# A graph layer on one core: four more row tiles gathered in the node stage, a row-fetched pair in the partial turn, and the last pair multiplied before the last output

## The diff under test

The four tiles of pair (c=3, u=1, r=1) of turns 0 and 1 are gathered raw in the node stage, into the buffers of the transposed sums and of the output, which are free until turn 2; turns 0 and 1 make a second raw pass each. Turn 24 fetches a row pair too, for pair (c=0, u=1, r=1) of the partial turn, which gathers 6 instead of 8 tiles before its last four. The last two half products come ahead of the output of the last pair of row tiles. The iota that shared the output buffer gets a buffer of its own. The numbering of raw passes (`raw_pass`), left out here in most places, follows.

```diff
-        settle_at = out_sb[0:1, :, :].rearrange("p t d -> p (t d)").bitcast(I32)[:, 0:16 * (NBLK + 1)]
+        settle_at = sb("settle_at", [1, 16 * (NBLK + 1)], I32)
+        more_raw = [aT_sb[:].rearrange("p h t n -> p h (t n)"), out_sb[:]]
...
+        def raw_pass(b):
+            return 2 * b if isinstance(b, int) and b < MORE else b + MORE
+
+        def own_raw(b):
+            return lambda t: raw[:, bass.ds(2 * b + t, 1), :].rearrange("p a d -> p (a d)")
...
-                        if not (static and b == NBLK - 1):
-                            fetch_rows(1 - z, 32 * c + 16 * s)
+                        fetch_rows(1 - z, 32 * c + 16 * s)
...
-            for r in range(RAW):
-                pool.indirect_dma_start(out=raw[:, r, :], out_offset=None, in_=x,
+            for r in range(RAW + 2 * MORE):
+                to = raw[:, r, :] if r < RAW else more_raw[(r - RAW) // 2][:, r % 2, :]
+                pool.indirect_dma_start(out=to, out_offset=None, in_=x,
                                         in_offset=bass.IndirectOffsetOnAxis(ap=src_early[:, r:r + 1], axis=0)
...
-                    gather(b, c, 0, 6 if c == 1 and not (isinstance(b, int) and b == 0) else 8)
+                    few = c == 1 and not (isinstance(b, int) and b == 0) or c == 3 and isinstance(b, int) and b < MORE
+                    gather(b, c, 0, 6 if few else 8)
                     gather(b, c, 1, 6 if c == 3 else 8)
             gather_block(0)
-            with pool.Fori(1, NBLK) as b:
+            gather_block(1)
+            with pool.Fori(2, NBLK) as b:
                 gather_block(b)
             pool.wait_ge(idx_staged, IT)
-            gather(NBLK, 0, 0)
+            gather(NBLK, 0, 0, 6)
             pool.wait_ge(msg_ready, 32 * NBLK - 2)
             pool.sem_inc(gather_turn, 1)
...
-                        if not last:
-                            fetch_rows(1 - z, 32 * c + 4 * j)
+                        fetch_rows(1 - z, 32 * c + 4 * j)
                         if (c, j) == (0, 1):
-                            raw_roots(b)
+                            raw_roots(raw_pass(b))
                         if (c, j) == (0, 6):
-                            raw_normalise(b)
+                            raw_normalise(raw_pass(b), own_raw(b))
                         if (c, j) == (0, 7) and done:
                             copy_aT(b)
...
                         if (c, j) == (1, 4):
-                            raw_copy_hT(b)
+                            raw_copy_hT(raw_pass(b))
+                        if (c, j) == (1, 5) and not done:
+                            raw_roots(raw_pass(b) + 1)
+                        if (c, j) == (2, 0) and not done:
+                            raw_normalise(raw_pass(b) + 1, lambda t: more_raw[b][:, t, :])
+                        if (c, j) == (2, 5) and not done:
+                            raw_copy_hT(raw_pass(b) + 1)
...
-                if isinstance(b, int) and b == 0:
-                    return 64 * c + 64
-                return 224 * b + (96 if c == 0 else 64 * c + 64)
+                if isinstance(b, int) and b < MORE:
+                    return 224 * b + (64 * c + 64 if b == 0 and c < 3 else 224 if b == 0 else [64, 96, 160, 192][c])
+                if isinstance(b, int) and b == NBLK:
+                    return 224 * b
+                return 224 * b + (32 if c == 0 else 64 * c)
...
                 if (c, u, r) == (3, 3, 1):
-                    dve.wait_ge(raw_ready, b + 1)
+                    dve.wait_ge(raw_ready, raw_pass(b) + 1)
                     rows = raw[:, bass.ds(2 * b, 2), :]
-                if (c, u, r) == (1, 1, 1) and turn:
+                if (c, u, r) == (3, 1, 1) and isinstance(b, int) and b < MORE:
+                    dve.wait_ge(raw_ready, raw_pass(b) + 2)
+                    rows = more_raw[b]
+                if (c, u, r) == (0 if isinstance(b, int) and b == NBLK else 1, 1, 1) and turn:
                     z, turns = turn
...
                 flush(IT - 1, 1)
-                finish_block(NBLK)
                 dve.wait_ge(seg_done, 2 * k - 2)
                 dve.wait_ge(edge_mm, 2 * k + 2)
                 last_half(2)
                 last_half(3)
+                finish_block(NBLK)
...
+                            if at == (1, 2) and not done:
+                                raw_statistics(raw_pass(b) + 1, lambda t: more_raw[b][:, t, :])
+                            if at == (1, 6) and not done:
+                                raw_scales(raw_pass(b) + 1)
                             if at == (2, 1):
-                                raw_rows(b)
+                                raw_rows(raw_pass(b), raw[:, bass.ds(2 * b, 2), :])
+                            if at == (3, 0) and not done:
+                                raw_rows(raw_pass(b) + 1, more_raw[b])
...
-            dve.wait_ge(raw_landed, 16 * RAW)
+            dve.wait_ge(raw_landed, 16 * (RAW + 2 * MORE))
...
-            edge_block(NBLK, turns=1, quads=2)
+            edge_block(NBLK, (1, NBLK // 2 + 1), turns=1, quads=2)
...
-                            raw_turn(b)
+                            raw_turn(b, raw_pass(b))
                         if (c, j) == (1, 6):
-                            raw_product(b)
+                            raw_product(raw_pass(b))
+                        if (c, j) == (2, 3) and isinstance(b, int) and b < MORE:
+                            raw_turn(b, raw_pass(b) + 1)
+                        if (c, j) == (2, 7) and isinstance(b, int) and b < MORE:
+                            raw_product(raw_pass(b) + 1)
...
-    src_raw = src_cols.reshape(128, blocks + 1, 64)[:, :blocks, 62:64].reshape(128, 2 * blocks)
+    by_turn = src_cols.reshape(128, blocks + 1, 64)
+    src_raw = np.concatenate([by_turn[:, :blocks, 62:64].reshape(128, 2 * blocks),
+                              by_turn[:, 0:2, 54:56].reshape(128, 4)], axis=1)
     src_rows = np.zeros((blocks + 2, 2, 128), src.dtype)
-    src_rows[:blocks] = src_cols.reshape(128, blocks + 1, 64)[:, :blocks, 22:24].transpose(1, 2, 0)
+    src_rows[:blocks] = by_turn[:, :blocks, 22:24].transpose(1, 2, 0)
+    src_rows[blocks] = by_turn[:, blocks, 6:8].T
```

More of the change, by code:

```diff
@@ L38, in gnn_program @@
     RAW = 2 * NBLK
+    MORE = 2
     NCUT = 256
@@ L45, in gnn_program @@
     assert EARLY == NPAIR - 1 and AW >= N + WIN and ZD + 2 * ZA + 2 * ZB == H * AW
-    assert src.shape[1] == 64 * (NBLK + 1) and src_raw.shape[1] == RAW
+    assert src.shape[1] == 64 * (NBLK + 1) and src_raw.shape[1] == RAW + 2 * MORE
     ctx = ExitStack()
@@ L85, in gnn_program @@
         src_all = sb("src_all", [P, 64 * (NBLK + 1)], I32)
-        src_early = sb("src_early", [P, RAW], I32)
+        src_early = sb("src_early", [P, RAW + 2 * MORE], I32)
         src_stage = sb("src_stage", [P, 4, 2 * TPG], I32)
@@ L366, in _ @@
                       allow_small_or_imprecise_dtypes=True).then_inc(iota_set, 1)
-            pool.iota(settle_at, pattern=[[PER, NBLK + 1], [0, 16]], base=-PER, channel_multiplier=0
+            pool.iota(settle_at[:], pattern=[[PER, NBLK + 1], [0, 16]], base=-PER, channel_multiplier=0
                       ).then_inc(consts_set, 1)
@@ L468, in seed, with raw_roots, raw_normalise, raw_copy_hT @@
                 nc.scalar.copy(ps_E[j % 4][0:TE], bias2[0:TE, 1, :, :]).then_inc(seeded, 1)
-            def raw_roots(b):
-                act.wait_ge(raw_moments, b + 1)
+            def raw_roots(n):
+                act.wait_ge(raw_moments, n + 1)
                 nc.scalar.activation(raw_root[:], raw_mv[:, :, 1], ACT.Sqrt, bias=eps_col[:, 0:1]).then_inc(raw_rooted, 1)
[L474 to L477, removed]
+            def raw_normalise(n, rows):
+                act.wait_ge(raw_scaled, n + 1)
+                if not (isinstance(n, int) and n == 0):
+                    act.wait_ge(raw_turned, n)
                 for t in range(2):
-                    last = nc.scalar.activation(raw_h[:, t, :], raw[:, bass.ds(2 * b + t, 1), :].rearrange("p a d -> p (a d)"),
+                    last = nc.scalar.activation(raw_h[:, t, :], rows(t),
                                                 ACT.Relu, bias=raw_shift[:, t:t + 1], scale=raw_scale[:, t:t + 1])
                 last.then_inc(raw_h_ready, 1)
-            def raw_copy_hT(b):
-                act.wait_ge(raw_turned, b + 1)
+            def raw_copy_hT(n):
+                act.wait_ge(raw_turned, n + 1)
                 nc.scalar.copy(hT_sb[:, 0, :, :], ps_B[:].rearrange("p (a n) -> p a n", a=4)).then_inc(raw_hT_ready, 1)
@@ L512, in seed_block @@
                 done = not (isinstance(b, int) and b < 2)
-                last = isinstance(b, int) and b == NBLK - 1
                 act.wait_ge(act_idx_loaded[1 - z], 16 * turns)
                 act.sem_inc(act_idx_seen, 1)
-                if not (isinstance(b, int) and (b == 0 or last)):
+                if not (isinstance(b, int) and (b == 0 or b == NBLK - 1)):
                     load_act_indices(b + 2, z)
```

(46 more changed lines are left out.)

## What the kernel has to compute

```python
h = jnp.maximum(_layernorm(x, axis=-1), 0.0)
node_t = h @ W_node + b_node
edge_t = edge_attr @ W_edge + b_edge
messages = node_t[src] * edge_t
aggregated = segment_sum(messages, dst, num_segments=6250)
out = x + aggregated @ W_out + b_out
```

## Baseline

| what | value |
|---|---|
| median of 3 runs | 1990.32 us |
| profiled execution | 1985.72 us, span 1983.9 us |
| TensorE busy | 1725.9 us (87%) |
| VectorE busy | 952.6 us (48%) |
| GpSimd busy | 1485.1 us (75%) |
| node-table gathers (L385) | 1510, mean 948 ns, idle before them 467.0 us in all |
| VectorE's products (L714) | 755, mean 687 ns, idle before them 598.0 us, of it 542.6 us for gathered rows |
| DMA share, 20 to 60 us and 60 to 80 us | 1.01 and 0.84 |
| granted TensorE clock, mean | 0.942 |

### Profiler output for the unedited kernel

How to read it: one execution, slowest core, us unless ns; L and a number is a source line. 1 busy time by engine, 2 the same in 40 slices (tenths; PEclk the granted TensorE clock), 3 DMA queues, 4 the chain that set the end, 5 groups by cost and what they waited for, 6 DMA issues and landing times.

```text
span 1983.9 us, 48515 instructions
## 1 busy us (share of the span) xinstructions
PE 1725.9 (87%) x10471; PEld 1537.8 (78%) x10471; DVE 952.6 (48%) x2109; ACT 584.7 (29%) x1027; POOL 1485.1 (75%) x1573
## 2 busy tenths in 40 slices
PE   8779888889888888898888898888888988988987
PEld 6668777778777787787777787887777877877876
DVE  6454444445444445445444444444444444444444
ACT  6523223223233232232232232232232232232231
POOL 7677777777777777777777777777777777777775
PEclk9889999998999999998998998999999998999998
DMA  9755556555555655655555555555555555555554
GB/s 307 246 155 175 167 162 183 173 163 183 173 163 172 184 163 172 183 164 172 175 171 172 174 170 174 173 164 181 171 164 173 173 172 173 172 174 172 161 181 128
DMA packets 138066, 348.59 MB, mean 176 GB/s; under 512 B 36231, under 2 KB 57049, under 8 KB 137817
## 3 DMA queue, kind: packets, MB, share of 16 engines
q0 software_dynamic: 75072, 205.10, 35.3%
q1 hardware_dynamic: 50022, 131.88, 20.4%
q10 hardware_dynamic: 12722, 9.46, 1.6%
HBM read 333.45 MB, written 12.85 MB: 175 GB/s over the span
## 4 chain that ended last, share of the span: by engine, by line
POOL 32%; issue 24%; DMA 18%; PE 12%; DVE 6%; DVEq 3%; ACTq 2%; SPq 1%; ACT 1%; POOLq 0%
POOL gathered L385 32%; DMA gathered<-node_table,src_stage 16%; PE ps_A L952 6%; PE ps_E L938 4%; DVE msg L714 4%; ACTq L508 2%; DMA x_ring<-in_x 1%; DVEq L718 1%; PE ps_E L912 1%; SPq L310 0%; DVE stat L582 0%; DMA x_ring<-row_at 0%; DVE aggT L723 0%; ACT ps_E L468 0%; PE ps_B L979 0%
## 5 line engine op out<-in xcount | busy, mean ns | idle before, releaser
L385 POOL DMA_INDIRECT gathered<-node_table,src_stage x1510 | 1432.0, 948 | 467.0 <-issue 430.4
L952 PEld LDWEIGHTS ps_A<-sel,msg 128*128 128x128 f32 x6440 | 884.2, 202 | 349.2 <-DVE msg L714 184.9
L952 PE MATMUL ps_A<-sel,msg 128*128 128x80 f32 x6440 | 886.0, 284 | 235.7 <-DVE msg L714 234.3
L938 PE MATMUL ps_E<-we_sb,e_sb 128*128 128x256 f32 x3224 | 913.8, 408 | 3.8 <-DMA e_sb<-in_edge 2.1
L468 ACT COPY ps_E<-bias 128x512 f32<-128x512 f32 x802 | 472.4, 589 | 1256.5 <-DVE msg L714 970.0
L714 DVE TENSOR_TENSOR msg<-ps_E,gathered 128x512 f32<-128x512 f32 x755 | 518.3, 687 | 598.0 <-DMA gathered<-node_table,src_stage 542.6
L938 PEld LDWEIGHTS ps_E<-we_sb,e_sb 128*128 128x128 f32 x3224 | 587.8, 202 | 57.5 <-ACT ps_E L468 2.9
L723 DVE TENSOR_TENSOR aggT<-aggT,ps_A 128x160 f32 x403 | 129.6, 322 | 278.6 <-PE ps_A L952 206.0
L682 DVE TENSOR_TENSOR sel<-ps_I,rel 128x320 f32<-128x320 f32 x403 | 193.8, 481 | 48.4 <-issue 44.9
L372 POOL DMA_INDIRECT raw<-in_x,src_early x50 | 47.5, 950 | 15.3 <-issue 14.9
L727 DVE COPY src_stage<-src_all 128x16 int32 (+1 forms) x100 | 18.2, 182 | 65.4 <-ACT aT_sb L490 65.4
(11 more groups left out here) (72 smaller groups left out, 270.8 us busy)
## 6 DMA issues: line engine op xcount, KB each, us to landing
e_sb<-in_edge SPq DMA_DIRECT2D x202, 512.0 KB
pair_rows<-node_table SPq DMA_DIRECT2D x1536, 1.0 KB
pair_rows<-node_table ACTq DMA_DIRECT2D x1536, 1.0 KB
x_ring<-node_table SPq DMA_DIRECT2D x1536, 1.0 KB
x_ring<-node_table ACTq DMA_DIRECT2D x1536, 1.0 KB
gathered<-node_table,src_stage POOLq DMA_INDIRECT x1514, 2.9
x_ring<-in_x SPq DMA_DIRECT2D x12, 512.0 KB, 6.3
node_table<-msg SPq DMA_DIRECT2D x24, 256.0 KB, 5.1
```

Source lines behind the costliest of these rows:

```text
L385: pool.indirect_dma_start(out=gathered[:, s, j, :], out_offset=None, in_=node_table, in_offset=bass.IndirectOffsetOnAxis(ap=src_stage[:, c ...
L938: last = nc.tensor.matmul(ps_E[j % 4][0:TE, t, :], e_sb[:, (j // 4) % 2, c * TE:(c + 1) * TE], we_sb[:], start=False, stop=True, skip_grou ...
L952: last = nc.tensor.matmul(ps_A[u % 2][:, h, 0:WIN], msg[0:TE, j % 4, t, h * P:(h + 1) * P], sel[0:TE, u % 2, 2 * r + t, :], start=(r == 0 ...
```

## A guess before measuring

GpSimd, issuing one gather after another about every 1.25 us, was taken to bound the edge stage. The terms -5.0 + 0.8 - 0.1 - 0.9 = -5.2 us gave 1985.1 us, range 1981.5 to 1988.0.

## On the chip

New time over old: 0.9974, so close to no change.

The change takes 1984.97 us (median of 9 runs, 1983.81 to 1986.83) against 1990.13 us for the kernel before, timed between them (9 runs, 1988.82 to 1994.09): ratio 0.9974, 95% interval 0.9964 to 0.9984, so 5.2 us faster, with 3.2 to 7.2 us possible.

What follows compares the result with a forecast made beforehand.

Steps and rivals of the forecast that it cites:

- a gather taken out is worth 1.25 us: Edge stage: each gather taken from GpSimd's row shortens it by 1.25 us; four moved to the node stage give -5.0 us.
- the second raw passes of turns 0 and 1: Turns 0 and 1: TensorE's extra passes, some 2.6 us each, fit its slack.
- the later start costs 0.8 us, 1.5 at most: Node stage: added gathers load busy DMA engines while the first node gather awaits the last table store; charged 0.8 us (0 to 1.5).
- the row pair in the partial turn is worth next to nothing: Partial turn: two gathers fewer free 2.5 us of GpSimd, but TensorE is almost solid there; credited 0.1 us.
- the last products ahead of the output are worth 0.9 us: Kernel end: two additions of 0.69 us leave the last pair's product but precede the last flush; credited 0.9 of 1.4 us.
- The way to slower: Last turn's fetched rows land late, or added raw traffic holds the first gather, 10 us together: 1995 us; slower 0.04.

Runs made afterwards that it cites:

- the first comparison: The whole change timed against the kernel before, in turn with it: 1984.97 us against 1990.13 us, ratio 0.9974.
- the first traces of the two kernels: Profiled executions of the kernel before (1985.72 us) and of the whole change (1984.19 us), taken before the follow-up runs.
- its second trace: Profile of the kernel before, run once more with nothing changed: 1984.86 us.

## Review

### Why the prediction was right, and where its terms were not

The main cause of the gain: four gathers left the row of 1510 that GpSimd issues one behind the other at 1.25 us, which is worth 5.0 us, of which some 2.3 us were lost again because the first gather now starts later; and the end of the kernel became 1.8 us shorter. Between a profiled execution of the kernel before and one of the change, of 1984.86 and 1980.45 us, 2.5 + 1.8 us can be read in the timelines. They are of two chips, on which the kernel before took 1985.18 and 1985.42 us in the median. The forecast of -5.2 us, just short of 0.3%, met the measured -5.2 us (-3.2 to -7.2). That it met it so exactly is luck: two of its terms were too small, one by 1.5 us and one by 0.9 us, and the errors go in opposite directions.

- **That a gather taken out is worth 1.25 us, because GpSimd bounds the edge stage: right.** GpSimd waited for VectorE never longer than 0.3 us before and after, and the distance from one gather to the next stayed at 1.25 us. With the four raw tiles alone, the gathers take 1965.34 - 75.41 = 1889.9 us from the first start to the last, instead of 1967.44 - 72.10 = 1895.3 us: 5.4 us less, four gathers of 1.25 us and a slightly quicker pace. The stage followed: from the first gather to the flush (the addition of sums to the aggregate) behind the first product of the partial turn it took 1886.2 us instead of 1891.3 us. So the second raw passes of turns 0 and 1 cost nothing that shows, as was forecast.

- **That the later start costs 0.8 us, 1.5 at most: mis-sized.** It is 2.1 to 2.7 us. The first gather may start when the whole node table is stored. Its last store was followed by the first gather after 2.80 us; with the four gathers of 128 rows in flight beside it after 4.93 us, with these four alone changed after 5.50 us, and with 16 rows in each of them after 2.64 us. The store itself landed 1.8 us after its issue before, 4.1 us in the change, 4.7 us with these four alone changed, and 1.8 us with 16 rows in each (though there it was also issued later, 2.2 us behind the last of them instead of 0.4 us). The idle time of GpSimd that they fill is free, the DMA engines that they load are not: from 66 to 70 us the DMA share was 0.60 in the kernel before and is 0.86 in the change. The Trainium skill says in "DMA: Bandwidth & Descriptors", section "Queues, rings and completion order", that every DMA engine takes turns between the queues that have work for it. The store that lands after 4.1 us instead of 1.8 us agrees with that, though no run here shows the turns themselves. The prediction saw that the store gates the first gather and that the engines were busy, and still charged 0.8 us without a row for it. It should have read the price from rows: in the kernel before, the 24 larger table stores (256 KB), most of them with raw gathers beside them, took 5.1 us in the median from issue to landing, the last one (128 KB), without them, 1.8 us.

- **That the row pair in the partial turn is worth next to nothing: right.** With it alone the kernel took 1984.82 us against 1985.18 us, ratio 0.9998 (0.9989 to 1.0007). Its last gather started 2.9 us sooner, but from the flush behind the first product of that turn to the flush ahead of the last half products (the last pair's product, made in two halves) it took 8.26 us, and 8.26 us before: TensorE works without a pause there. Nor did the fetched rows come late; their product shows no wait.

- **That the last products ahead of the output are worth 0.9 us: right as far as it went, but only half.** The last flush does come 0.9 us sooner (2.44 instead of 3.30 us after the one before it). But the last store was issued 1.8 us sooner, counted from that earlier flush: the four matmuls behind the last flush took 1.13 us in place of 2.08 us. In the kernel before, the granted clock had already fallen to 0.50 of full speed (1.2 GHz) when they began; with the new order they began while it was still 1.00 (2.4 GHz), and it fell only as the last of them ended. Before, TensorE stood idle twice ahead of them, 1.29 and 1.32 us with one product between; now once, 1.8 us. This second half is no sure gain: of four profiled executions with the new order, one (with 16 rows in each added gather) had the clock fall before them, and they took 2.08 us again. With the order alone changed the kernel took 1984.13 us, ratio 0.9995 (0.9986 to 1.0004), which alone would not show a gain.

- **The way to slower, late fetched rows and a first gather held up, 10 us together: did not come**, but its second half came in small, 2.3 us of it.

So the forecast's -5.0 + 0.8 - 0.1 - 0.9 became -5.0 + 2.3 - 0.0 - 1.8 = -4.5 us in the traces. The timed runs say 5.2 and 5.4 us, with 2 us to either side; whether there is a further part, the runs cannot say.

### What to carry to other kernels

Where one engine issues work without a pause, each piece taken out is worth its full distance to the next (here 1.25 us), as long as the stretch is bound by that engine; behind the last wait for it another engine can set the pace, and pieces taken out there were worth nothing here. Work moved into an engine's idle time should be priced by what ends that idle time: if a transfer ends it and the moved work is a transfer too, read from the trace how long such a transfer takes with company. At the end of a kernel, where engines follow one another, put what the last result needs ahead of what it doesn't.

### What the runs showed of the hardware that was not expected

The pace of GpSimd's gathers is not the same from one measurement to another. The same changed kernel took 1984.97 us in the first comparison and 1980.45 us in the last. In its two traces the 1508 gathers start on average (1966.87 - 74.69) / 1507 = 1.2556 us and (1962.69 - 74.42) / 1507 = 1.2530 us apart; over the whole row that is 3.9 us, where these two executions differ by 3.7 us (1984.19 and 1980.45 us). The kernel before moved along with it (1990.13 against 1985.42 us), so the ratios agree (0.9974 and 0.9973), while the first traces of the two kernels, subtracted, give 1.5 us. Before traces are subtracted, the pace in them should be compared. What sets that pace no run here shows.

The granted clock of TensorE fell in the last 10 us of this kernel, where TensorE waits twice for 1.3 us with one product of 1.1 us between, and in one of four executions with the new order also in the single wait of 1.8 us. The four matmuls of the last product took 2.08 us at 0.50 and 1.13 us at 1.00. In the kernel before, the granted clock was 1.00 up to 1975 us, 0.82 in the mean of the next us, in the second wait, and 0.50 behind that:

```profile
1975.00:1976.00 1.00, 0.00 (x0) 0.00 (x0) 0.26 (x1) 0.00 (x0) 0.00 (x0) 0.82 0.06 17
1976.00:1977.00 1.00, 0.88 (x2) 0.79 (x3) 0.00 (x0) 0.00 (x0) 0.00 (x0) 0.50 0.02 8
```

These are windows of its second trace; the columns are the stretch, its length, busy time and instructions of TensorE, its weight loads, VectorE, ScalarE and GpSimd, the granted clock, the DMA share and GB/s.
